# One step of a cross-attention and feed-forward kernel weighs its values with stationary blocks of 32 query tokens where it had 64

## The chip, the cores and the metric

The kernel runs on one core of one Trainium2 chip. The metric is the device time of one execution in microseconds (us), lower is better. Three runs of the kernel before stand at 311.23, 312.5 and 314.15 us.

## The reference, cut to what matters

64 sequences of 64 tokens with 256 features go through one layer: cross attention with 16 heads of 16 features, then a feed-forward part whose activations are rounded to 8 bits and whose weights to three values.

```python
x = x + xattn(layernorm(x), ctx, mask, Wq, bq, Wk, bk, Wv, bv, Wo, bo, gamma, beta, rs)
x = x + ffn(layernorm(x), norm_w, w_gv, w_out)
...
# inside xattn, for each sequence b and head h:
scores = clip(q @ k.T / sqrt(16), -50, 50)          # 64 queries x 64 keys
scores = where(mask > 0.5, scores, -10000); scores = clip(scores, -50, 50)
probs = softmax(scores); probs = probs / (probs.sum(-1) + 1e-8)
attended = probs @ v                                 # 64 queries x 16 features
```

The change lies in the last line, `probs @ v`, which the kernel calls weighing.

## The kernel before, in words

**Tiles and groups.** The 4096 tokens make 32 tiles of 128 tokens (two sequences each). Tiles are handled in groups: group 0 and group 8 (`LAST`) have two tiles, groups 1 to 7 have four. All attention of a group comes one step before its feed-forward part, so step k does, interleaved on every engine, the attention of group k, the feed-forward part of group k-1 (called f in the code), and the projections, scores and first weighing of group k+1. Steps 0 and 1 are written out by hand (`first_step`, `second_step`). Steps 2 to 5 are a hardware loop (`Fori(2, LAST - 2)`, line 299), in which k is a register and not a Python number. Steps 6 and 7 (`step(LAST - 2, ...)`, `step(LAST - 1, ...)`, lines 301 and 302) call the same Python function with a number, so their instructions stand behind the loop in a straight line, and `finish` is step 8. Each engine runs its instructions in the order in which its `step` writes them; semaphores join the engines.

**Weighing.** `weigh(k, t)` (line 736) does one tile t of four in group k. For each of 8 heads h and 2 halves c of the features it multiplies a stationary block of `probs` (128 keys of the tile's two sequences by `wide` query tokens) with a moving block of `v_bd`, which has 34 columns: 16 value columns and one of ones for each of the two sequences. The result lands in a PSUM bank, query tokens on partitions, starting at partition `row`; `tile_position=(0, row)` says which columns of the array the block takes. With `wide` = 64 a tile needs 16 matmuls, with `wide` = 32 it needs 32. The operands are f32, and the trace holds two weight loads and two matmul passes for every such matmul. `wide` (line 752) is 32 where k is the loop's register and 64 where it is a number: in the loop that is weighing tiles 1 to 3 of groups 2 to 5, and tile 0 of groups 3 to 6.

**Order around the change.** A step begins on TensorE (`step`, line 867) with `z_turn(f)` (L800), `weigh(k, 1)`, `weigh(k, 2)` (L758), `gate(f, 0)` (L826), `weigh(k, 3)`, `value(f, 0)` (L826), then `av_turn` (L772), the next gate and value and `o_project` (L784) in turn with the feed-forward part of the other tiles, then the projections (L668), scores (L730) and `weigh(k + 1, 0)` of the next group. `down` (L859) and `h_turn` (L848) are the second feed-forward matmul and the transposition ahead of it. ScalarE copies z8T out of PSUM (L1147), loads the table for SiLU (L1072) and forms SiLU of the gate (L1156). VectorE takes the weighed values out with a reciprocal (`share`, L1415) and a scaling (`normalise`, L1422), tile by tile, then does `ahead_stats` of group k+2 (L1367, four instructions, or two where that group is group 8), then `hidden(f, 0)` (L1508), for which it needs SiLU and value; `value(f, 1)` on TensorE waits for `hidden(f, 0)`. GpSimd clips the fourth tile's probabilities (L418), splits the next group's inputs (L308, L313) and forms reciprocal roots (L445 and its sum on L443), which VectorE uses on L1456.

Of the kernel before, what the change touches and what calls it, by code (L numbers as in the profile page):

```python
# [29 lines left out]
BATCH, SEQ, D = 64, 64, 256  # L30
# [14 lines left out]
LAST = (TOKENS // P + LEAD - 1) // TILES  # L45
# [13 lines left out]
def nth(k, per_group, i):  # L59

    return k * per_group + i + 1
# [6 lines left out]
def tiles(k):  # L68

    if first_group(k):  # L70
        return range(LEAD, TILES)
    if isinstance(k, int) and k == LAST:
        return range(TILES - LEAD)
    return range(TILES)


def halves(k):
    return range(tiles(k)[0] // 2, tiles(k)[-1] // 2 + 1)
# [23 lines left out]
def build_program(nc, x, ctxT, maskT, slots, wqT, wkT, wvT, woT, bqc, bkc, bvc, bo, gamma, beta, rscale,  # L102
                  norm_w, wgvT, woutT, ident, out):
    stack = ExitStack()
    with stack:
# [518 lines left out]
        def _(pe):  # L624
# [111 lines left out]
            def weigh(k, t, where=None):  # L736


                if t < 3:
                    pe.wait_ge(probs_ready, nth(k, 3, t))  # L740
                else:
                    pe.wait_ge(last_probs_ready, nth(k, 2, 1))
                if t == tiles(k)[0]:
                    pe.wait_ge(v_copied, nth(k, HALVES, halves(k)[-1]))
                if where is None:
                    where = bank[WEIGH_BANK[t]]
                    if 0 < t < 3 and not (isinstance(k, int) and k == LAST):
                        pe.wait_ge(xT_copied, nth(k + 1, KC, t - 1))
                    elif t == 3:
                        pe.wait_ge(av_ready, nth(k, TILES, 0))  # L750
                where = where[:, 0:2 * HPC * VS].rearrange("p (e h j) -> p e h j", e=2, h=HPC)
                wide = SEQ if isinstance(k, int) else SEQ // 2
                for h in range(HPC):
                    for c in range(KC):
                        for first in range(0, SEQ, wide):
                            row = c * SEQ + first
                            at = (c * SLOTS + h % SLOTS) * SEQ + first
                            mm = nc.tensor.matmul(where[row:row + wide, :, h, :],  # L758
                                                  probs[:, t, h // SLOTS, at:at + wide],
                                                  v_bd[:, t, c * HPC + h, :], start=True, stop=True, tile_position=(0, row))  # L760
                mm.then_inc(weighed, 1)
# [105 lines left out]
            def step(k, attend, ahead, far):  # L867
# [6 lines left out]
                def att(part, t):  # L874
                    if attend and t in (tiles(k) if part in (scores, weigh) else halves(k)):
                        part(k, t)

                def nxt(part, t):
                    if ahead and t in (tiles(k + 1) if part in (scores, weigh) else halves(k + 1) if part is v_project else range(KC)):
                        part(k + 1, t)  # L880

                if not first_group(f):
                    z_turn(f)
                att(weigh, 1)
                att(weigh, 2)
                feed(gate, 0)
# [968 lines left out]
```

## Time and profile before

| what | value |
|---|---|
| runs | 311.23, 312.5, 314.15 us; median 312.5 us |
| the profiled execution's own time | 311.58 us |
| its span, first to last instruction | 309.8 us |
| mean granted TensorE clock | 0.994 |
| busy share of the span: TensorE matmul, weight loads | 91%, 68% |
| busy share: VectorE, ScalarE, GpSimd | 86%, 83%, 65% |

Times in the profile are counted from the first instruction of the span. TensorE's matmuls (PE) are pipelined and overlap its weight loads (PEld), so a busy PE is not a PE at its peak. A bracket behind a row tells how long the engine was idle before it, and what ended that; "issue" means that the profile shows nothing it waited for. Some matmul records are missing, so that a group of four can show as three.

### The profile page before, as it was taken

What the parts mean: (1) busy time and instruction counts of PE and PEld (TensorE: products, weight loads), DVE (VectorE), ACT (ScalarE), POOL (GpSimd) and SP (SyncE); (2) the same over time, 40 slices, a digit from 0 to 9 for tenths busy, and PEclk for the clock granted to TensorE, in tenths of its full rate; (3) what the DMA queues carried; (4) which work ended last, traced back from release to release, by engine and by line L of the source; (5) the groups of instructions that cost most, each with busy time, mean ns of one, the idle gap of its engine ahead of it and who ended that gap; (6) DMA issues with size and microseconds to landing.
All of it is one profiled execution on the core that took longest, in us unless ns stands there. A gap on an engine that the chain in (4) does not pass through costs nothing.

```text
span 309.8 us, 10744 instructions
## 1 busy us (share of the span) xinstructions
PE 282.5 (91%) x4098; PEld 211.0 (68%) x4122; DVE 265.9 (86%) x709; ACT 255.7 (83%) x336; POOL 201.2 (65%) x388
## 2 busy tenths in 40 slices
PE   7889689888899989999999989999999998889885
PEld 2778377676567857787678856787778776755453
DVE  2896869997799879996999889996999599969985
ACT  3955987869789997999899988998899879866582
POOL 7066779797676669756876677666956573571641
PEclk9999799999999999999999999999999999999999
DMA  7893240035001420052004300132003100110012
GB/s 240 251 310 130 71 138 0 2 80 162 2 2 44 149 85 0 17 169 85 0 17 125 100 29 0 45 108 87 0 19 104 54 2 17 53 37 2 0 37 68
DMA packets 19711, 22.00 MB, mean 71 GB/s; under 512 B 2144, under 2 KB 17632, under 8 KB 19424
## 3 DMA queue, kind: packets, MB, share of 16 engines
q1 hardware_dynamic: 18704, 21.06, 22.0%
q10 hardware_dynamic: 976, 0.53, 0.6%
q8 instruction: 19, 0.31, 0.4%
q14 instruction: 12, 0.10, 0.1%
HBM read 17.39 MB, written 4.19 MB: 70 GB/s over the span
## 4 chain that ended last, share of the span: by engine, by line
PE 66%; DVE 19%; issue 7%; ACT 7%; DVEq 0%; ACTq 0%
PE bank L668 18%; PE gv_ps L826 10%; PE ffn_ps L859 7%; PE bank L758 6%; PE bank L784 6%; DVE wraw L1508 6%; PE gv_ps L730 6%; DVE hmax L1519 4%; PE ffn_ps L848 4%; DVE stat L1367 2%; PE bank L658 2%; PE ffn_ps L865 2%; ACT h8T L1170 2%; PE bank L865 1%; PE ffn_ps L800 1%
## 5 line engine op out<-in xcount | busy, mean ns | idle before, releaser
L826 PE MATMUL gv_ps<-w_gv,z8T 128*128 128x512 bf16 x236 | 61.5, 380 | 7.5 <-issue 2.7
L1156 ACT ACTIVATE sg<-gv_ps,cg 128x1024 f32<-128x1024 f32 x32 | 35.7, 1116 | 13.0 <-PE gv_ps L826 13.0
L1165 ACT ACTIVATE h<-wraw,hq 128x1024 int16<-128x1024 f32 x31 | 35.6, 1148 | 11.4 <-DVE hq L1531 11.1
L1508 DVE SCALAR_TENSOR_TENSOR wraw<-gv_ps,cg,sg 128x1024 f32<-128x1024 f32 x32 | 40.8, 1276 | 2.7 <-ACT sg L1156 2.0
L826 PEld LDWEIGHTS gv_ps<-w_gv,z8T 128*128 128x128 bf16 x256 | 22.4, 98 | 27.0 <-issue 3.6
L1519 DVE TENSOR_REDUCE hmax<-wraw 128x1 f32<-128x1024 f32 x32 | 38.7, 1210 | 0.5
L1140 ACT ACTIVATE probs<-gv_ps 128x1024 f32<-128x1024 f32 x32 | 31.8, 1026 | 2.9 <-PE gv_ps L730 2.7
L859 PE MATMUL ffn_ps<-w_out,h8T 128*128 128x256 bf16 x232 | 30.2, 273 | 3.3 <-ACT h8T L1170 3.3
L1170 ACT ACTIVATE h8T<-ffn_ps 128x1024 bf16<-128x1024 int16 x29 | 29.6, 1019 | 2.1 <-PE ffn_ps L848 1.9
L784 PE MATMUL bank<-w_o,avT 128*128 128x256 f32 x128 | 30.3, 380 | 0.4 <-ACT avT L1183 0.4
L758 PEld LDWEIGHTS bank<-v_bd,probs 128*32 128x32 f32 (+1 forms) x1504 | 25.4, 118 | 7.3 <-DVE probs L1406 2.7
L758 PE MATMUL bank<-v_bd,probs 128*32 128x34 f32 (+1 forms) x1504 | 28.1, 207 | 1.8 <-DVE probs L1406 1.8
L308 POOL TENSOR_TENSOR xhT_low<-xhT,xhT_high 128x512 fp32r<-128x512 f32 (+1 forms) x16 | 19.0, 1207 | 16.3 <-ACT xhT_high L1088 16.3
L859 PEld LDWEIGHTS ffn_ps<-w_out,h8T 128*128 128x128 bf16 x232 | 21.4, 98 | 11.5 <-ACT h8T L1170 6.7
L784 PEld LDWEIGHTS bank<-w_o,avT 128*128 128x128 f32 x128 | 24.2, 190 | 5.5 <-ACT avT L1183 0.9
L435 POOL TENSOR_TENSOR xb<-xb,beta_b 128x256 f32<-128x256 f32 x32 | 24.3, 792 | 0.0
L401 POOL TENSOR_SCALAR xh<-x_t,rstd,neg_m_rstd 128x256 f32<-128x256 f32 x32 | 22.0, 701 | 0.6 <-issue 0.4
L1415 DVE RECIPROCAL zr<-bank 128x16 f32<-128x16 f32 x31 | 7.9, 255 | 16.7 <-PE bank L758 16.1
L1110 ACT ACTIVATE q_bd<-bank,bq_s,slot_m 128x512 f32<-128x512 f32 (+1 forms) x32 | 22.0, 745 | 0.0
L730 PE MATMUL gv_ps<-q_bd,kT 32*64 32x128 f32 x1024 | 19.4, 279 | 2.4 <-issue 2.0
L1130 ACT ACTIVATE v_bd<-bank 64x512 f32<-64x512 f32 x30 | 18.3, 611 | 2.1 <-PE bank L668 1.8
L848 PEld LDWEIGHTS ffn_ps<-eye,h 128*128 128x128 bf16 x232 | 13.8, 98 | 8.8 <-issue 6.0
(183 smaller groups left out, 729.8 us busy)
## 6 DMA issues: line engine op xcount, KB each, us to landing
y_out<-wraw SPq DMA_DIRECT2D x30, 128.0 KB, 1.7
ctx_t<-ctxT SPq DMA_DIRECT2D x14, 256.0 KB, 3.3
x_t<-x SPq DMA_DIRECT2D x7, 512.0 KB, 3.9
xb<-x SPq DMA_DIRECT2D x7, 512.0 KB, 4.5
wraw<-wgvT SPq DMA_DIRECT2D x2, 1024.0 KB, 7.8
wraw<-woutT SPq DMA_DIRECT2D x1, 1024.0 KB, 12.1
x_t<-x SPq DMA_DIRECT2D x2, 256.0 KB, 2.8
xb<-x SPq DMA_DIRECT2D x2, 256.0 KB, 7.0
```

What stands on the lines that cost most here:

```text
L668: mm = nc.tensor.matmul(where, still(a, i), moving(b, i), start=n == 0, stop=n == len(passes) - 1)
L730: mm = nc.tensor.matmul(gv_bank[r][e * SEQ:(e + 1) * SEQ, at:at + SLOTS * SEQ], kT[r * BLOCK:(r + 1) * BLOCK, c, s * SEQ:(s + 1) * SEQ], q ...
L758: mm = nc.tensor.matmul(where[row:row + wide, :, h, :], probs[:, t, h // SLOTS, at:at + wide], v_bd[:, t, c * HPC + h, :], start=True, sto ...
L784: mm = nc.tensor.matmul(where[:, j * D:(j + 1) * D], avT[:, t, c, :], w_o[:, c, :], start=c == 0, stop=c == KC - 1)
L826: mm = nc.tensor.matmul(gv_ps[:, part, half, :], z8T[:, i, t * P:(t + 1) * P], w_gv8[:, i, at:at + GROUP], start=i == 0, stop=i == KC - 1)
L859: mm = nc.tensor.matmul(ffn_bank(k, t)[:, 0:D], h8T[:, t % 2, i, :], w_out8[:, i, :], start=i == 0, stop=i == HC - 1)
L1140: nc.scalar.activation(probs[:, t, :, :], gv_all[:, :, t % 2 * n:t % 2 * n + n], ACT.Exp, scale=HD ** -0.5).then_inc(exp_done, 1)
L1156: nc.scalar.activation(sg[:, t % 2, :], gv_ps[:, 1, :, :].rearrange("p a n -> p (a n)"), ACT.Silu, scale=cg[:, t:t + 1]).then_inc(silu_rea ...
L1165: nc.scalar.activation(h8[:, t % 2, :], h_t[:, t % 2, :], ACT.Copy, scale=hq[:, t % 2:t % 2 + 1]).then_inc(h8_ready, 1)
L1170: nc.scalar.activation(h8T[:, t % 2, :, :].rearrange("p c n -> p (c n)"), ffn_bank(k, t)[:, :].bitcast(I16), ACT.Copy).then_inc(h8T_copied, 1)
L1508: nc.vector.scalar_tensor_tensor(out=h_t[:, b, :], in0=gv_ps[:, 0, :, :].rearrange("p a n -> p (a n)"), scalar=cg[:, t:t + 1], in1=sg[:, b ...
L1519: nc.vector.tensor_reduce(hmax[:, b:b + 1], h_t[:, b, :], AX.X, ALU.max, apply_absolute_value=True).then_inc(hmax_ready, 1)
```

## The change

The block width of the three weighings of step 6 that are written with a number (`weigh(6, 1)`, `weigh(6, 2)`, `weigh(6, 3)`) becomes 32. `weigh(6, 0)` was issued by the loop and had 32 already. Step 7, step 8 and the first two steps keep 64.

```diff
-                wide = SEQ if isinstance(k, int) else SEQ // 2
+                wide = SEQ if isinstance(k, int) and k != LAST - 2 else SEQ // 2
                 for h in range(HPC):
                     for c in range(KC):
                         for first in range(0, SEQ, wide):
```

On TensorE this is the place right behind the loop's end: the transposition of the feed-forward input (L800), the weighing of tiles 1 and 2, the first gate (L826), the weighing of tile 3, and the first value (L826). `64x2x17` is the result of a block of 64 tokens, two sequences and 17 columns.

```order
 L800 MATMUL ffn_ps<-eye,z 128x128 x7
-L758 MATMUL bank<-v_bd,probs 64x2x17 [waits xT_copied,probs_ready]
-L758 MATMUL bank<-v_bd,probs 64x2x17 x15
-L758 MATMUL bank<-v_bd,probs 64x2x17 [waits xT_copied,probs_ready]
-L758 MATMUL bank<-v_bd,probs 64x2x17 x15
+L758 MATMUL bank<-v_bd,probs 32x2x17 [waits xT_copied,probs_ready]
+L758 MATMUL bank<-v_bd,probs 32x2x17 x31
+L758 MATMUL bank<-v_bd,probs 32x2x17 [waits xT_copied,probs_ready]
+L758 MATMUL bank<-v_bd,probs 32x2x17 x31
 L826 MATMUL gv_ps<-w_gv,z8T 128x512 [waits silu_ready,exp_done,z8T_copied]
 L826 MATMUL gv_ps<-w_gv,z8T 128x512 x3
```

Each weighing has twice as many matmuls, 48 more in all, in the same place and with the same waits on its first one; nothing else on TensorE moves, and the rows of VectorE, ScalarE, GpSimd and SyncE are the same before and after.

## Rows read from the trace of the kernel before

**Rows 1.** Busy time by stretch, steps 5, 6, 7, each from its weigh 1.
```profile
core 0: us, PE busy (x) PEld busy (x) DVE busy (x) ACT busy (x) POOL busy (x), PEclk, DMA share, GB/s
...
176.51:209.75 33.24, 32.07 (x568) 24.55 (x569) 30.41 (x85) 30.57 (x40) 23.83 (x45) 1.00 0.18 54
209.75:243.18 33.43, 32.90 (x436) 25.36 (x436) 29.74 (x82) 30.67 (x40) 22.88 (x44) 1.00 0.17 50
243.18:275.23 32.05, 29.49 (x365) 22.42 (x366) 28.18 (x76) 26.21 (x35) 17.89 (x39) 1.00 0.11 33
```

**Rows 2.** Timeline, step 6 (64 tokens): start, us, engine, line, tiles, shapes, count.
```profile
209.75 2.06 PE L758 MATMUL bank<-v_bd,probs 128*64 128x34 f32 x64
209.77 1.36 POOL L418 TENSOR_SCALAR probs<-probs,top 128x512 f32<-128x512 f32 x2 [1.34 <-ACT probs L1140]
209.91 1.07 ACT L1147 ACTIVATE z8T<-ffn_ps 128x1024 bf16<-128x1024 int16 x1
...
211.00 1.28 ACT L1072 ACT_TABLE_LOAD   x1
...
211.97 0.81 PE L826 MATMUL gv_ps<-w_gv,z8T 128*128 128x512 bf16 x3 [0.16 <-issue]
...
212.71 1.13 PE L758 MATMUL bank<-v_bd,probs 128*64 128x34 f32 x32
212.81 1.11 ACT L1156 ACTIVATE sg<-gv_ps,cg 128x1024 f32<-128x1024 f32 x1 [0.32 <-PE gv_ps L826]
...
213.77 1.04 PE L826 MATMUL gv_ps<-w_gv,z8T 128*128 128x512 bf16 x4
...
213.88 0.26 DVE L1415 RECIPROCAL zr<-bank 128x16 f32<-128x16 f32 x1 [1.16 <-PE bank L758]
...
214.52 0.74 DVE L1367 BATCH_NORM_STATS2 stat<-x_t 128x6 f32<-128x256 f32 x2
...
215.18 1.27 DVE L1508 SCALAR_TENSOR_TENSOR wraw<-gv_ps,cg,sg 128x1024 f32<-128x1024 f32 x1
...
216.73 0.81 PE L826 MATMUL gv_ps<-w_gv,z8T 128*128 128x512 bf16 x3 [0.19 <-issue]
```

**Rows 3.** Chain that ended last, rest of step 6: start, us, engine, tile, line, count.
```profile
217.54 1.73 PE bank L784 x8
...
238.26 0.49 ACT v_bd L1130
...
240.59 1.05 PE ffn_ps L859 x8
```

**Rows 4.** Timeline, step 5, the loop's last pass (32 tokens).
```profile
176.51 1.46 PE L758 MATMUL bank<-v_bd,probs 128*32 128x34 f32 x128
...
178.19 0.81 PE L826 MATMUL gv_ps<-w_gv,z8T 128*128 128x512 bf16 x3 [0.23 <-issue]
...
178.93 0.77 PE L758 MATMUL bank<-v_bd,probs 128*32 128x34 f32 x64
...
179.86 0.81 PE L826 MATMUL gv_ps<-w_gv,z8T 128*128 128x512 bf16 x3 [0.16 <-issue]
...
180.37 1.39 DVE L1367 BATCH_NORM_STATS2 stat<-x_t 128x6 f32<-128x256 f32 x4
...
181.68 1.27 DVE L1508 SCALAR_TENSOR_TENSOR wraw<-gv_ps,cg,sg 128x1024 f32<-128x1024 f32 x1
...
207.40 1.04 PE L859 MATMUL ffn_ps<-w_out,h8T 128*128 128x256 bf16 x8
```

**Rows 5.** Timeline, later in step 6, GpSimd and VectorE.
```profile
224.25 0.27 POOL L443 TENSOR_SCALAR ve<-mv,rs 128x2 f32<-128x2 f32 x1
...
228.91 1.03 DVE L1456 SCALAR_TENSOR_TENSOR x<-dg,rstd,xb 128x256 f32<-128x256 f32 x2
```

**Rows 6.** Timeline, TensorE in step 2, the first pass through the loop (32 tokens).
```profile
74.34 1.48 PE L758 MATMUL bank<-v_bd,probs 128*32 128x34 f32 x128
...
77.81 0.39 PE L826 MATMUL gv_ps<-w_gv,z8T 128*128 128x512 bf16 x1 [0.89 <-issue]
```

## Prediction

> **What bounds the kernel now.** I read the busy times step by step first. Step 6, the one that is changed, lasts 33.43 us, and TensorE's matmuls are busy for 32.90 of it, VectorE for 29.74 and ScalarE for 30.67 [rows 1]. So this step is TensorE's more than any other's: in step 7 it has 29.49 of 32.05 us. The granted clock is 1.00 in all three steps, so none of what follows is a matter of the clock.
>
> A busy TensorE may still be one that nobody waits for, so the timeline of the step's beginning comes second. There the order is: weighing tiles 1 and 2 (209.75, 2.06 us), the first gate (211.97), weighing tile 3 (212.71, 1.13 us), the first value (213.77 to 214.81). VectorE waits 1.16 us for the weighing of tile 3, takes the result up at 213.88, does two statistics instructions at 214.52, and begins the first hidden product at 215.18; TensorE's second value at 216.73 comes right behind the end of that product at 216.45 [rows 2]. The weighing is thus on the path: weigh 3, VectorE's share and normalise, statistics, hidden, second value.
>
> The chain of waits comes third, to see whether what is won here is kept. From 217.54 to 238.26 it has 19 pieces, all of TensorE, without a wait between them; then ScalarE's copy of v (waiting for TensorE's projection), ScalarE's copy of h8T, and the last `down`, 240.59 to 241.64 [rows 3]. An earlier second value therefore pulls the whole rest of the step along, as long as the other engines follow.
>
> **The change part by part.** It removes 16 matmuls from each of three weighings and puts 32 narrower ones there. The trace of before holds both shapes at the same place of a step, so nothing has to be taken from elsewhere: step 5 is the loop with 32 tokens [rows 4], step 6 the straight code with 64 [rows 2].
>
> 1. Weigh 1 and 2 together: 2.06 us with 64 tokens, 1.46 us with 32. What counts is when the gate begins after them: 211.97 - 209.75 = 2.22 us against 178.19 - 176.51 = 1.68 us. Gain 0.54 us. The gate could not begin earlier than its input, z8T, which ScalarE has ready at 209.91 + 1.07 = 210.98; the new beginning is 209.75 + 1.68 = 211.43, so 0.45 us of cover is left.
> 2. Weigh 3: 1.13 us against 0.77 us, gain 0.36 us. Its other inputs don't hold it: GpSimd's clip ends at 211.13 [rows 2], and weigh 3 would begin at 211.43 + 0.74 = 212.17.
> 3. Together, from the start of weigh 1 to the end of the first value: 214.81 - 209.75 = 5.06 us against 180.67 - 176.51 = 4.16 us. Gain 0.90 us on TensorE.
> 4. On VectorE: the first hidden product begins 5.43 us after weigh 1 in step 6 and 5.17 us after it in step 5. That looks like a gain of 0.26 us only. But step 5 has four statistics instructions ahead of it (1.39 us), step 6 only two (0.74 us), since the group that it looks ahead to has two tiles. Taken off, step 6 with narrow blocks should stand at 5.17 - 0.65 = 4.52 us, that is 0.91 us earlier than now: at 214.27 in place of 215.18.
> 5. What else the hidden product needs: the first value ends near 213.9. SiLU cannot begin before the table load ends, 211.00 + 1.28 = 212.28, and an instruction of some 0.2 us behind it (an estimate); so it moves from 212.81 to about 212.5 only, and ends near 213.6. That is 0.7 us ahead of 214.27, and costs nothing.
> 6. The second value moves with the hidden product, from 216.73 to about 215.8. Then the chain of TensorE pieces moves as a whole. GpSimd gains less, as little as SiLU's 0.3 us, since its split of the next group waits for ScalarE behind SiLU. The root that VectorE takes from it has much room: GpSimd begins it at 224.25, VectorE's use is at 228.91 [rows 5]; 0.6 us less of 4.7 is no wait. ScalarE's copies at the end of the step wait for TensorE and follow it.
> 7. The 48 new matmuls (96 passes in the trace, and as many weight loads) cost no time beyond this, since the 1.46 and 0.77 us of the loop contain theirs. No DMA, no wait and no instruction of another engine is added.
>
> The sum is -0.90 us. Its bounds: at best all that the weighings get shorter, 0.60 + 0.36 = 0.96 us; at worst what the rivals below say. I take 0.90, the figure that was read at the same place of a neighbouring step. Against the profiled execution's 311.58 us (span 309.8 and 1.8 around it) it gives 310.7; that execution lies 0.9 us below the median of the runs, 312.5, inside their 311.23 to 314.15. The gain is a fixed amount and not a share, so the median to expect is 312.5 - 0.9 = 311.6 us. Step 6 should then last 33.43 - 0.90 = 32.53 us.
>
> **A rule against it.** The rows show 128 narrow passes in 1.46 us where 64 wide ones take 2.06 [rows 2, 4]: a narrow pass costs 11 ns of the stretch, a wide one 32 ns. The Trainium skill, TensorEngine Tiling (Array Packing), section Instruction Overhead, says that each matmul has an overhead of about 60 cycles, so that one moving column costs as much as sixty, and that a dimension that is small already gives nothing to split for. By that rule, with 34 moving columns, twice the matmuls should take about twice the time. The same page's Key Properties say that tiles of the array work independently of each other, and the rows side with that: four blocks of 32 side by side hide what each of them costs.
>
> **The rivals.**
>
> *The gain is absorbed.* The whole of step 5 with narrow blocks, from weigh 1 to the end of the last `down`, takes 208.44 - 176.51 = 31.93 us [rows 4]; step 6 with wide ones takes 241.64 - 209.75 = 31.89 us [rows 2, 3]. Read so, the block width changes nothing, because VectorE (29.74 us busy) sets the step. For it: in step 5 the hidden product gains only 0.26 us. Against it: the two statistics account for the other 0.65, and step 6 does not have them. Should VectorE have other work in that gap, 0.26 us is left: 312.2 us. Partial absorption lies between.
>
> *The straight code is not fed fast enough: slower.* Narrow blocks ask for 48 more matmuls in the same or a shorter time. In the first pass through the loop, where the code is new, there is a pause of 0.89 us in the middle of four gate matmuls that have no wait between them, right behind the 128 narrow passes; the passes after that do not have it [rows 6, 4]. Step 6 is new code too. One such pause eats the gain (0.89 - 0.90 = 0); two of them, one behind each stretch of narrow blocks, make it 0.88 us slower: 313.4 us. The point from which it decides is 0.90 us of pauses between 209.75 and the first value. Against it: in that first pass the first narrow blocks themselves ran at full pace, 1.48 us, and wide blocks behind the loop's end show no pause. The Trainium skill, Runtime: NRT & Kernel Launch, section Instruction fetch mechanics, says that code is fetched ahead in sequence and that a taken branch breaks this; by that the pause belongs to the loop's entry and not to its exit, and no run here shows it yet.
>
> *The passes cost in straight code what wide ones do: slower.* If every pass took the 32 ns of the wide ones, the three weighings would be 6 x 16 passes longer: 96 x 0.032 = 3.1 us, so 315.6 us. Against it stand all passes of the loop [rows 4, 6], the first among them.
>
> *The change does not do what it says.* The order of instructions shows 32 matmuls in the place of 16 three times, so this is left out.
>
> **How the numbers follow.** The forecast, a gain between 0.6 and 1.1 us: 0.68. Absorbed, a gain between 0 and 0.6: 0.17. Pauses in the straight code, slower: 0.11. Passes at the wide pace: 0.02. Something else: 0.02. A measurement of this kernel tells about 1% (3 us) from no change. The forecast and the first rival lie far inside that, and so does the second; only the spread of the runs (311.23 to 314.15) or the third rival leads out. So faster by over 1%: 0.03; within 1%: 0.93; slower by over 1%: 0.04. The range goes from 310.3, the forecast less the spread that the runs show below their median, to 313.4, the second rival; the forecast's own range is 310.3 to 312.7.
>
> **What would show it right or wrong.** Right: in step 6 a row of 128 narrow passes of about 1.46 us and one of 64 of about 0.77 us; the gate 1.7 us after weigh 1; the hidden product 4.5 us after it; the step at 32.5 us; steps 5 and 7 as they were. Wrong by absorption: the hidden product early, but a new wait of TensorE for VectorE or ScalarE later in the step, and the step above 33 us. Wrong by pauses: idle time put down to "issue" between the first weighing and the first value. A step 7 that is longer by what step 6 gains would make the last claim wrong, that the gain is kept to the end.

## The result, and the profile after

The changed kernel takes 313.48 us (median of 22 runs, 311.49 to 317.81); the kernel before, timed beside it, takes 311.93 us (22 runs, 309.39 to 314.72). The ratio is 1.0054, with a 95% interval of 1.0033 to 1.0075; it leaves out four slow executions of the changed kernel (316.32 to 317.81 us), which the median holds. The forecast was 0.90 us less; it became 1.55 us more.

The busy times by stretch show where it went. The rows are steps 5, 6, 7 and 8 of the changed kernel, each from its weigh 1; the first three answer to [rows 1].

```profile
core 0: us, PE busy (x) PEld busy (x) DVE busy (x) ACT busy (x) POOL busy (x), PEclk, DMA share, GB/s
177.04:210.26 33.22, 32.06 (x567) 24.53 (x569) 30.41 (x85) 30.53 (x40) 23.78 (x45) 1.00 0.16 53
210.26:245.26 35.00, 32.05 (x532) 24.41 (x533) 29.75 (x82) 30.56 (x40) 22.89 (x44) 1.00 0.16 48
245.26:277.31 32.05, 29.47 (x365) 22.40 (x366) 28.18 (x76) 26.21 (x35) 17.90 (x39) 1.00 0.10 33
277.31:311.90 34.59, 28.07 (x212) 16.60 (x214) 26.86 (x52) 20.35 (x23) 13.69 (x29) 1.00 0.08 28
```

Of these four only step 6 changed: 35.00 us against 33.43, which is 1.57 us. Step 5 is 33.22 against 33.24, step 7 is 32.05 in both. (The two profiled spans differ by 2.1 us; the other 0.53 us lie ahead of step 5, which begins at 177.04 in place of 176.51.) That 1.57 is so near the 1.55 of the medians is in part chance. The time of an execution goes with its mean granted clock over the span: 10 of the 22 executions of the changed kernel have one below 0.99 and take 314.2 to 317.8 us, where 8 of the 82 executions of the kernel before that were timed with the experiments have one. Among those at 0.993 to 0.995 the means are 312.64 us (12 executions) and 311.88 (64), 0.76 us apart. Whether the pause described below varies from one execution to the next, or lowers the clock behind it, no run here separates. In the four stretches shown the granted clock is 1.00. TensorE's matmuls are busy for less time than before (32.05 against 32.90 us), so the step holds 2.95 us without a matmul where it held 0.53.

The timeline of the step's beginning answers to [rows 2]; the columns are start, us, engine, line, tiles, shapes, count and the idle time before.

```profile
210.26 1.37 PE L758 MATMUL bank<-v_bd,probs 128*32 128x34 f32 x128
...
211.79 0.81 PE L826 MATMUL gv_ps<-w_gv,z8T 128*128 128x512 bf16 x3 [0.16 <-DVE av L1422]
...
212.53 0.68 PE L758 MATMUL bank<-v_bd,probs 128*32 128x34 f32 x54
...
212.92 1.10 ACT L1156 ACTIVATE sg<-gv_ps,cg 128x1024 f32<-128x1024 f32 x1
...
215.61 0.29 PE L758 MATMUL bank<-v_bd,probs 128*32 128x34 f32 x10 [2.40 <-issue]
215.61 0.17 PEld L758 LDWEIGHTS bank<-v_bd,probs 128*32 128x32 f32 x9 [2.51 <-issue]
...
215.96 0.26 DVE L1415 RECIPROCAL zr<-bank 128x16 f32<-128x16 f32 x1 [3.42 <-PE bank L758]
...
217.25 1.27 DVE L1508 SCALAR_TENSOR_TENSOR wraw<-gv_ps,cg,sg 128x1024 f32<-128x1024 f32 x1
```

Weigh 1 and 2 run as forecast (1.37 us for 128 passes). Weigh 3 runs 54 of its 64 passes, and then TensorE stands still for 2.40 us, its weight loads too, in a row of equal matmuls that have no wait between them. The first hidden product begins 6.99 us after weigh 1 in place of 5.43: 1.56 us later, of which 2.40 are the pause and -0.84, the rest, the narrow blocks. The chain that ended last goes through the pause, and the profile's list of DMA queues has one packet of q8, a queue of the kind `instruction`, more than before, where it had 19:

```profile
212.60 0.61 PE bank L758 x48
213.22 2.40 issue
215.61 0.29 PE bank L758 x6
```
```profile
q8 instruction: 20, 0.33, 0.4%
```

That queue was the lead. The trace's DMA records give each of its packets 16,384 bytes. In the kernel before it has none between 109 us and 212.63 us, inside step 6, so the later passes of the loop loaded no code again. One packet lies at the pause: the transfers of the stretches 210 to 213.3 us and 213.3 to 214.3 us show first the 512 KB of the context for the next group and a store of 128 KB (q1, 65% of the sixteen DMA engines' time), and then that one packet.

```profile
q1 hardware_dynamic: 429, 0.65, 65.0%
```
```profile
q8 instruction: 1, 0.02, 5.8%
```

**The theory that I tested (code theory).** TensorE's straight code arrives in pieces of one packet, and TensorE stops where it has run through a piece before the next has come. A piece of 256 instructions fits: counting each weight load, each pass and each semaphore, register and branch instruction as one, the pause of step 2 [rows 6] and this one lie 5 x 256 instructions apart in the program. Narrow blocks are 64 more instructions a tile in less time, so the end of a piece is reached sooner. **The rival (block theory):** narrow blocks in the straight code pause by themselves, wherever their code lies.

### The profile page after: what moved, and what is told of

The parts are those of the page before. It is cut to its first block, busy times and chain, and to the rows that moved or that the text cites. A ratio compares the mean times of both kernels' runs of the same rounds, so it can differ in the third digit from the quotient of the medians.

```text
span 311.9 us, 10935 instructions
## 1 busy us (share of the span) xinstructions
PE 281.6 (90%) x4193; PEld 211.4 (68%) x4218; DVE 266.1 (85%) x709; ACT 255.8 (82%) x336; POOL 201.8 (65%) x388
## 4 chain that ended last, share of the span: by engine, by line
PE 63%; DVE 19%; issue 8%; ACT 7%; POOL 2%; DVEq 0%; ACTq 0%; POOLq 0%
PE bank L668 18%; PE gv_ps L826 10%; PE ffn_ps L859 7%; PE bank L784 6%; PE bank L758 6%; DVE wraw L1508 6%; PE gv_ps L730 6%; DVE hmax L1519 4%; PE ffn_ps L848 4%; PE bank L658 2%; DVE stat L1367 2%; ACT h8T L1170 2%; PE ffn_ps L800 1%; ACT probs L1140 1%; ACT q_bd L1110 1%
## 5 line engine op out<-in xcount | busy, mean ns | idle before, releaser
L826 PE MATMUL gv_ps<-w_gv,z8T 128*128 128x512 bf16 x235 | 61.3, 380 | 7.3 <-issue 2.9
L826 PEld LDWEIGHTS gv_ps<-w_gv,z8T 128*128 128x128 bf16 x256 | 22.4, 98 | 26.8 <-DVE wraw L1508 3.6
L758 PEld LDWEIGHTS bank<-v_bd,probs 128*32 128x32 f32 (+1 forms) x1600 | 24.5, 116 | 9.9 <-issue 4.8
L784 PE MATMUL bank<-w_o,avT 128*128 128x256 f32 x128 | 30.3, 380 | 0.4 <-ACT avT L1183 0.4
L784 PEld LDWEIGHTS bank<-w_o,avT 128*128 128x128 f32 x128 | 24.2, 190 | 5.5 <-ACT avT L1183 0.9
L848 PEld LDWEIGHTS ffn_ps<-eye,h 128*128 128x128 bf16 x232 | 13.7, 98 | 8.8 <-issue 6.0
```

Source lines behind the costliest of these rows:

```text
L758: mm = nc.tensor.matmul(where[row:row + wide, :, h, :], probs[:, t, h // SLOTS, at:at + wide], v_bd[:, t, c * HPC + h, :], start=True, sto ...
L784: mm = nc.tensor.matmul(where[:, j * D:(j + 1) * D], avT[:, t, c, :], w_o[:, c, :], start=c == 0, stop=c == KC - 1)
L826: mm = nc.tensor.matmul(gv_ps[:, part, half, :], z8T[:, i, t * P:(t + 1) * P], w_gv8[:, i, at:at + GROUP], start=i == 0, stop=i == KC - 1)
```

## The experiments

Ten runs of eight kernels. Each diff is against the changed kernel unless it says otherwise; "step 6" is the time from its weigh 1 to that of step 7.

**1. Tiles 1 and 2 narrow, tile 3 wide.**

```diff
-wide = SEQ if isinstance(k, int) and k != LAST - 2 else SEQ // 2
+wide = SEQ if isinstance(k, int) and (k != LAST - 2 or t == 3) else SEQ // 2
```

> Changed kernel, but the weighing of tile 3 of step 6 back at 64 tokens; only tiles 1 and 2 stay at 32. Code theory (TensorE's code comes in pieces of 256 instructions of 64 bytes, and the changed kernel reaches the end of a piece before the next has come): 64 instructions fewer stand ahead, so the end of the piece falls behind the second value, about 4 us later in the step; no pause over 0.3 us, gate 1.5 to 1.7 us after weigh 1, step 6 at 32.8 to 33.0 us. Block theory (narrow blocks in straight code pause by themselves, about once per 190 passes): 128 passes are too few for one, or the pause stays in weigh 1 and 2 and the step is over 34 us.

Measured: 310.62 us (10 runs), ratio 0.9973 (0.9947 to 0.9998). Its timeline, and step 6:

```profile
209.49 1.37 PE L758 MATMUL bank<-v_bd,probs 128*32 128x34 f32 x128
210.79 1.04 PE L826 MATMUL gv_ps<-w_gv,z8T 128*128 128x512 bf16 x4
211.76 1.13 PE L758 MATMUL bank<-v_bd,probs 128*64 128x34 f32 x32
```
```profile
209.49:242.23 32.74, 32.55 (x502) 24.68 (x500) 29.74 (x82) 30.56 (x40) 22.89 (x44) 1.00 0.18 52
```

No pause, and step 6 is 0.69 us shorter than with wide blocks. 128 narrow passes alone, in the same place, do not pause.

**2. Only tile 3 narrow.** One run.

```diff
+wide = SEQ if isinstance(k, int) and (k != LAST - 2 or t < 3) else SEQ // 2
```

> Changed kernel, but tiles 1 and 2 of step 6 back at 64 tokens; only the weighing of tile 3, in which the pause stands, stays at 32. Code theory: 128 instructions fewer stand ahead, the end of the piece falls behind weigh 3 by far; weigh 3 in one piece of about 0.77 us, step 6 at about 33.43 - 0.36 = 33.1 us. Block theory: the pause of about 2.4 us stays in weigh 3, the step is near 35.4 us.

```profile
214.23 0.77 PE L758 MATMUL bank<-v_bd,probs 128*32 128x34 f32 x64
```
```profile
211.27:244.34 33.07, 32.88 (x471) 24.97 (x469) 29.71 (x82) 30.59 (x40) 22.87 (x44) 1.00 0.17 51
```

The weighing that held the pause runs through in 0.77 us when its code lies 128 instructions earlier, and step 6 gains 33.43 - 33.07 = 0.36 us. The whole was 312.75 us, but this execution was 1.5 us behind before step 6 began, and one run says nothing on that. With the first experiment: neither weighing pauses alone, both together do, and the two gains are 0.69 + 0.36 = 1.05 us.

**3. The context load taken off the packet's way.** All blocks of step 6 are narrow; SyncE issues the 512 KB load for group 7 in the step before, ahead of a store.

```diff
-                if k < LAST:
+                if k < LAST and k != LAST - 2:
                     sp.wait_ge(ctx_split, nth(k, KC, 1))
                     load_ctx(k + 1)
...
+                    if t == 2 and f == LAST - 4:
+                        sp.wait_ge(ctx_split, nth(LAST - 2, KC, 1))
+                        load_ctx(LAST - 1)
                     store(f, t)
```

> Changed kernel; SyncE issues the load of the context of group 7 (512 KB) ahead of the store of tile 2 of group 4, some 5 us earlier, so that it is over before step 6 begins. If the code piece waits behind this load on the DMA engines: it starts near 212.1 in place of 213.35, the pause shrinks from 2.40 to 1.0 to 1.5 us and step 6 from 35.00 to about 33.8 us. If the delay of the code piece has nothing to do with the load, the pause stays at 2.3 to 2.5 us and the step at 35.0.

Measured: 311.35 us, ratio 1.0000 (0.9972 to 1.0028).

```profile
212.65 0.69 PE L758 MATMUL bank<-v_bd,probs 128*32 128x34 f32 x54
214.29 0.29 PE L758 MATMUL bank<-v_bd,probs 128*32 128x34 f32 x10 [0.95 <-issue]
```
```profile
210.23:243.94 33.71, 32.57 (x535) 24.47 (x533) 29.74 (x82) 30.53 (x40) 22.82 (x44) 1.00 0.12 35
```

The pause stands at the same pass, the 54th, and lasts 0.95 us in place of 2.40. The packet starts at 211.64, which is 1.41 us after weigh 1, where it was 213.35, or 3.09 us after it. So the load held the packet back by about 1.7 us, and without it a pause remains, a little under the 1.0 us expected at least, that takes all that the narrow blocks give: step 6 is 33.71 us against 33.43 with wide ones.

**4. The same code 40 instructions further on.** TensorE adds 1 to a semaphore that nobody waits for, 40 times, ahead of its first matmul. One run.

```diff
+            for _ in range(40):
+                pe.sem_inc(stood_pe, 1)
```

> Changed kernel with 40 semaphore increments (one instruction each, nobody waits on them) ahead of TensorE's first matmul, where it is idle; all code behind stands 40 instructions further. Code theory: the pause comes 40 instructions earlier, that is after about 34 of the 64 passes of weigh 3 in place of 54, and ends at the same place of the step, so it is 2.5 to 2.8 us long; step 6 near 35.0 us. Block theory: the pause stays behind the 54th pass of weigh 3.

The time, 321.44 us, means nothing here: the first matmul begins at 8.27 us in place of 2.16. What counts is the place of the pause. First the changed step, then step 2:

```profile
218.91 0.51 PE L758 MATMUL bank<-v_bd,probs 128*32 128x34 f32 x34
221.66 0.49 PE L758 MATMUL bank<-v_bd,probs 128*32 128x34 f32 x30 [2.24 <-issue]
```
```profile
80.19 1.36 PE L758 MATMUL bank<-v_bd,probs 128*32 128x34 f32 x112
83.71 0.34 PE L758 MATMUL bank<-v_bd,probs 128*32 128x34 f32 x16 [2.15 <-issue]
```

40 instructions are 20 passes with their weight loads, and the pause came 20 passes earlier, behind the 34th. Its length was missed: 2.24 us where 2.5 to 2.8 were expected. Step 6 took 36.30 us where 35.0 were expected, with a lower granted clock behind the pause (last section). The pause of step 2 moved from the fourth gate matmul into the last 16 passes of weigh 2. The pause belongs to a place in the code and not to a block.

**5. Tiles 1 to 3 of step 1 narrow too.** 192 instructions more ahead of step 6.

```diff
-wide = SEQ if isinstance(k, int) and k != LAST - 2 else SEQ // 2
+wide = SEQ if isinstance(k, int) and k != LAST - 2 and (k != 1 or t < 1) else SEQ // 2
```

> Changed kernel, and the weighings of tiles 1 to 3 of step 1 at 32 tokens as well, which puts 192 more instructions ahead of everything behind them. Code theory: the ends of pieces in step 6 now fall into weigh 2 (its next piece was asked for in the loop long before) and into the first o_project; weigh 3 runs through in about 0.77 us, hidden product 4.5 us after weigh 1, step 6 at 32.4 to 32.7 us, that is the 0.9 us that the prediction had. Block theory: step 6 keeps a pause of 2.4 us in its narrow blocks and is near 35 us. In step 1 a pause of up to 1 us may come, or a gain of up to 1 us.

Measured: 313.22 us (12 runs), ratio 1.0037 (1.0005 to 1.0069). Step 6 and step 1:

```profile
213.30 1.37 PE L758 MATMUL bank<-v_bd,probs 128*32 128x34 f32 x128
...
215.57 0.77 PE L758 MATMUL bank<-v_bd,probs 128*32 128x34 f32 x64
```
```profile
213.30:245.67 32.37, 31.81 (x532) 24.31 (x533) 29.73 (x82) 30.45 (x40) 22.88 (x44) 1.00 0.17 52
```
```profile
48.95 0.54 PE L758 MATMUL bank<-v_bd,probs 128*32 128x34 f32 x37 [2.37 <-issue]
```

Step 6 is written exactly as in the changed kernel, has no pause, and takes 32.37 us: 1.06 less than with wide blocks, 2.63 less than in the changed kernel. By the count an end of a piece falls into weigh 2 here, and TensorE passes it without a pause; the packet ahead of it had come in the loop, at 146.16 us, long before. But the kernel is slower, since the same thing now happens in step 1 (2.37 us after 91 of 128 passes, where up to 1 us was expected) and in step 2 (1.55 us within weigh 3).

**6. Step 1 narrow, step 6 wide.** Against the kernel before.

```diff
-wide = SEQ if isinstance(k, int) else SEQ // 2
+wide = SEQ if isinstance(k, int) and (k != 1 or t < 1) else SEQ // 2
```

> The kernel before with only the weighings of tiles 1 to 3 of step 1 at 32 tokens; step 6 has 64 throughout. Both theories: step 6 at 33.4 us as before. Its difference to the run with both is what narrow blocks in step 6 are worth when the end of a code piece does not fall among them: 0.9 us by the code theory, -1.6 us by the block theory.

Measured: 313.95 us (10 runs), ratio 1.0050 (1.0016 to 1.0084). The pause of step 1 is there without step 6's narrow blocks, and step 6 is 33.43 us as before:

```profile
46.77 0.78 PE L758 MATMUL bank<-v_bd,probs 128*32 128x34 f32 x37 [2.76 <-issue]
```
```profile
212.38:245.81 33.43, 32.91 (x436) 25.35 (x436) 29.75 (x82) 30.68 (x40) 22.87 (x44) 1.00 0.16 50
```

It is the control for experiment 5: the extra code by itself does not change step 6, and 33.43 - 32.37 = 1.06 us is what its narrow blocks give.

**7. Tiles 1 and 2 narrow in steps 6 and 7.** Counted in the program, no end of a piece is reached here soon after the one before.

```diff
-wide = SEQ if isinstance(k, int) and k != LAST - 2 else SEQ // 2
+wide = SEQ if isinstance(k, int) and (k not in (LAST - 2, LAST - 1) or t not in (1, 2)) else SEQ // 2
```

> Edit: in steps 6 and 7 alike tiles 1 and 2 weigh with 32 tokens a block, tiles 0 and 3 with 64; 128 instructions more than the changed kernel has in step 6's tile-3 form. Code theory (TensorE's code comes in pieces of 256 instructions, and it pauses where it runs through a piece before the next has come): counted from the pause seen in the changed kernel, the ends of pieces now fall at the first o_project of step 6, at the end of weigh 1 of step 7 and at the first o_project of step 7, each more than 4 us behind the end before it or the start of the piece before; no pause inside the blocks. Step 6 32.7 us (as with tiles 1 and 2 narrow there alone), step 7 32.05 - 0.6 = 31.3 to 31.5 us; the whole some 1.4 us under the kernel before, ratio 0.9955 (0.993 to 0.998). Rival (narrow blocks far into the loop's last steps pause by themselves, wherever the code lies): step 7 shows a pause of 1 us or more in its blocks and is not under 32 us, ratio 0.998 or above.

Measured: 310.51 us (12 runs), ratio 0.9982 (0.995 to 1.0014). Steps 6 and 7:

```profile
209.51:242.34 32.83, 32.64 (x503) 24.75 (x501) 29.72 (x82) 30.55 (x40) 22.82 (x44) 1.00 0.17 52
242.34:273.74 31.40, 29.19 (x432) 21.73 (x430) 28.22 (x76) 26.08 (x35) 17.87 (x39) 1.00 0.11 33
```

The steps came out as counted: 33.43 - 32.83 = 0.60 and 32.05 - 31.40 = 0.65 us less, no pause in either. The ratio fell just on the rival's side of 0.998, and with its interval it settled nothing (see experiment 10); the rival's own sign, a step 7 with a pause and not under 32 us, did not come.

**8. The same, and tile 3 of step 7 narrow.** One run. This was the test of the count, since the theory names the pass.

```diff
+wide = SEQ if isinstance(k, int) and (k not in (LAST - 2, LAST - 1) or t == 0 or (k == LAST - 2 and t == 3)) else SEQ // 2
```

> Edit: the same as the kernel with tiles 1 and 2 narrow in steps 6 and 7, and tile 3 of step 7 narrow too: 64 instructions more, all in weigh 3 of step 7. Code theory: an end of a piece now falls some 113 of 128 instructions (about 56 of 64 passes) into weigh 3 of step 7, which is reached under 3 us after the piece was asked for, so a pause of 1.3 to 2.4 us stands there, and step 7 is 32.3 to 33.5 us against 31.3 to 31.5 without tile 3; step 6 stays at 32.7 us. Rival (no pause that goes by the place in the code): weigh 3 of step 7 runs through in 0.77 us, step 7 is 31.0 to 31.2 us. If the pause stands at another pass than about the 56th, the count of the pieces is wrong.

```profile
245.49 0.70 PE L758 MATMUL bank<-v_bd,probs 128*32 128x34 f32 x57
247.36 0.27 PE L758 MATMUL bank<-v_bd,probs 128*32 128x34 f32 x7 [1.17 <-issue]
```
```profile
243.22:275.63 32.41, 29.05 (x464) 21.47 (x462) 28.22 (x76) 26.08 (x35) 17.91 (x39) 1.00 0.11 33
```

A pause stands behind the 57th pass, where about the 56th was named, and it costs what was gained: step 7 is 32.41 us, 1.01 more than in experiment 7. The pause, 1.17 us, is a little under the 1.3 to 2.4 expected. The whole was 311.99 us.

**9 and 10. Experiments 1 and 7 timed once more**, side by side on one chip.

> The kernel with tiles 1 and 2 of step 6 alone narrow, timed once more and in more rounds, on the same chip as the next. Code theory: no pause, step 6 32.7 us as before, 0.7 us less than the kernel before in its trace; ratio 0.9977 (0.996 to 0.9995). Rival (the first timing's 0.9973 was the spread of the runs): ratio 1.000, interval on both sides of 1 by like amounts.

> The kernel with tiles 1 and 2 narrow in steps 6 and 7, timed once more. Code theory: steps 6 and 7 at 32.8 and 31.4 us, 1.25 us less than the kernel before in its trace; ratio 0.996 (0.9945 to 0.998). Rival (what step 7 gives in the trace is handed back somewhere, as the first timing's 0.9982 would have it): ratio 0.998 or above, and no lower than the kernel with step 6 alone.

Measured, against a kernel before at 312.34 us: narrow in step 6 alone 311.99 us, ratio 0.9993 (0.9962 to 1.0023); in steps 6 and 7 309.99 us, ratio 0.9926 (0.9899 to 0.9953). The traces repeat those of the first timing: step 6 is 32.85 us in experiment 9; in experiment 10 steps 6 and 7 are 32.74 and 31.36 us. So the first repeat stays open: 0.6 to 0.7 us in the trace's step 6 is 0.2%, about what these timings can just not tell. The second is faster than the kernel before in the repeat, and on its side, if not clear of 1, in the first timing. By its trace it should be 1.25 us faster, ratio 0.996, between its two timings. It is the version that I would keep. Where in the timing the 0.9926 exceeds the trace's gain, the granted clock of the single executions explains a part: 4 of the 12 stand at 1.000, against 1 of the 23 of the kernel before. Among those at 0.993 to 0.995 the means are 310.58 us (7 executions) and 312.20 (19), 1.62 us apart; in experiment 7 they are 310.76 (7) and 311.84 (9), 1.08 apart. The trace's 1.25 us lies between the two.

## Why the prediction was wrong

By the steps of its own sum:

1. *Weigh 1 and 2, gain 0.54.* Right, a little small. The gate began 1.53 us after weigh 1 where 1.68 was read from the loop and 2.22 stood before; with this part alone step 6 gained 0.69 (experiment 1), 0.58 to 0.69 over its repeats.
2. *Weigh 3, gain 0.36.* Right to the hundredth, when it ran alone (experiment 2).
3. *Together 0.90.* Right in kind, and a little small: 1.06 us without a pause (experiment 5), above the 0.96 that the prediction allowed at best.
4. *Hidden product 4.52 us after weigh 1.* It came 4.37 us after it in experiment 5 (217.67 against 213.30), and 6.99 us in the changed kernel.
5. *SiLU about 0.3 us earlier, no bound.* Right: it began 2.66 us after weigh 1 where it had been 3.06, and nobody waited for it.
6. *The rest of the step moves as a whole.* Right, but with the other sign: the hidden product came 1.56 us later and the step got 1.57 us longer. In experiment 5 the product came 1.06 us earlier and the step got 1.06 us shorter. That also does away with the first rival: neither gain nor loss was absorbed.
7. *"The 48 new matmuls … cost no time beyond this, since the 1.46 and 0.77 us of the loop contain theirs."* This step failed. The loop's passes that I read ran code that was already there. The first pass, where it was new, was the row to read for straight code [rows 6], and its 0.89 us pause stood in the text as a rival and not in the sum. In the changed kernel the same kind of pause cost 2.40 us: 2.40 - 0.84 = 1.56 us slower.

The rival that named this had the mechanism and the wrong price. It took 0.89 us for a pause, so that one pause would have cancelled the gain and only two could make the kernel slower. What the 0.89 us left out is that the packet shares the DMA engines with whatever is on its way. In step 2 of the kernel before a load was ending: the share of the DMA engines is 0.59 from 74.0 to 74.5 us and 0.15 from 75.0 to 75.5, and the packet started at 75.40, by the count 1.0 us after TensorE had entered the piece ahead of it. In step 6 of the changed kernel it started 2.6 us after TensorE had entered the piece ahead, behind the 512 KB of context; the share falls away just where the packet comes:

```profile
211.50:212.00 0.50, 0.34 (x16) 0.23 (x5) 0.43 (x3) 0.49 (x1) 0.50 (x3) 1.00 0.96 234
...
212.50:213.00 0.50, 0.50 (x53) 0.47 (x55) 0.04 (x1) 0.49 (x3) 0.50 (x2) 1.00 0.64 234
213.00:213.50 0.50, 0.22 (x22) 0.10 (x13) 0.00 (x0) 0.50 (x2) 0.43 (x1) 1.00 0.29 98
213.50:214.00 0.50, 0.00 (x0) 0.00 (x0) 0.00 (x0) 0.50 (x2) 0.00 (x0) 1.00 0.00 0
```

Experiment 3 shows that this is the cause of the size: with the load gone early, 0.95 us is left, next to the 0.89 of step 2. The load could have been seen beforehand: the DMA share of the stretch in which the code would be fetched stands in the windows view of the kernel before (0.76 between 209.75 and 211.97).

The kernel before fetches the piece of that number at about the same time (its packet starts at 212.63, 2.88 us after weigh 1) and shows no pause. With wide blocks the 192 instructions that the change adds are not there, and by the count the end of the piece comes only in the transposition on L848 at 228.43 us, long after the packet. The loop's exit was not what mattered either. The pauses of experiments 5 and 6 stand in step 1, ahead of the loop, and that of experiment 8 in step 7. The Trainium skill, Runtime: NRT & Kernel Launch, section Instruction fetch mechanics, which the rival cited, connects stalls with taken branches and holds the crossing into the next stretch of straight code to be mostly hidden. Here that held for wide blocks, and not where enough narrow ones stood in a row: pauses from 0.95 to 2.76 us stand in straight code.

The rule weighed in the prediction (the Trainium skill, TensorEngine Tiling (Array Packing), section Instruction Overhead) did not show itself: 128 narrow passes took 1.37 us in straight code where 64 wide ones took 2.06. The third rival falls with it.

**What was shown and what was argued.** Shown: the pause goes with the place in the code (experiments 4, 5, 8), it vanishes or appears as the count says (1, 2, 5, 7, 8), and its length follows the load (3). Inferred from the times of the packets only: that q8 carries TensorE's code, and that a piece is asked for when TensorE enters the one before it. The next packet fits it where TensorE comes to the counted end of a piece without a pause: in the kernel before at 228.43 us, packet at 229.22; in experiment 7 at about 216.5 (o_project, L784, from 216.56), packet at 217.13. By that count the packet of the changed kernel was asked for 60 passes into weigh 1, some 0.5 us after 210.26; without the load (experiment 3) the packet started about 0.9 us later, took 1.2 us, and TensorE went on 1.4 us behind its end, 3.5 us in all. The change runs 256 instructions in about 2.3 us. When a piece is asked for stays open all the same: in the changed kernel the packet after the pause started only at 219.69 us, 4.1 us after TensorE had gone on, while the DMA engines stood idle from 216 to 219.5 us; and the one at 257.85 us started 1.2 us ahead of the counted end, at 259.02.

## What to carry to other kernels

A change that puts more instructions into the same stretch of straight code can have a price that neither busy times nor the rows of a loop show: read the durations from code that runs for the first time, count the instructions, and look at which DMAs are on their way there. A gap put down to "issue" within a row of equal matmuls, with one packet of a queue `instruction` ending shortly before it does, was in every case here code that came late. Fewer instructions in that stretch, or an end of a piece that fell elsewhere, took it away; moving a large load shortened it from 2.40 to 0.95 us. Narrow blocks were worth their 0.3 to 0.4 us a tile wherever the code was there in time.

## What the hardware did that I had not expected

- TensorE resumed 1.2 to 1.5 us after its packet had ended, in every such pause of these runs. Times in us, from the DMA records of the queue and the timelines:

```
kernel, step              packet starts  took   ends     TensorE resumes
before, step 2            75.40          1.04   76.44    77.81
changed, step 6           213.35         0.94   214.29   215.61
experiment 3, step 6      211.64         1.21   212.85   214.29
experiment 4, step 6      219.25         0.94   220.19   221.66
experiment 8, step 7      244.96         0.99   245.95   247.36
```

- A semaphore increment is not free on TensorE: 40 of them in a row, in experiment 4, took 8.27 - 2.16 = 6.11 us, 0.15 us each.
- In experiment 4 the granted clock was 1.00 from 45 us up to the pause and 0.79 in the 8.3 us behind it, a mean between the two levels of 1.2 and 2.4 GHz; behind the like pause of the changed kernel it stayed at 1.00. Why the one and not the other is open.

```profile
221.70:230.00 8.30, 8.30 (x67) 5.29 (x67) 6.74 (x13) 4.32 (x7) 6.48 (x11) 0.79 0.01 2
```
